# A routing stage rebuilt from 32-row strips in a graph-attention and routed-attention kernel

## What was changed

The four gathers of a tile now write 32-row strips of one PSUM bank, with 32 columns of weights each, and three transposes follow a copy of that bank. The pooled rows come from `y_sb`, the mixing product, by weights `pool_w`, instead of from gathered sums and a product with the mixing weights. Context rows and pooled rows are kept in strips of a bank, the scatter contracts over one 32-row strip in plain fp32, and the graph logits are made in 64x64 halves. Since `y_sb` is read by TensorE first, VectorE masks it (`unrouted`) later.

```diff
 # VectorE
 def att_logits(g):
-    att = bank[ATT_BANK][:, :].rearrange("p (t m) -> p t m", t=T)
-    for i in range(2):
-        r = parts(i)
-        ins = nc.vector.tensor_tensor(att_v[r, :, :], att[r, :, i * L:(i + 1) * L], wide(sm(SHARED)[r]), ALU.add)
-    step(ins)
+    att = bank[ATT_BANK][:, 0:T * L].rearrange("p (t m) -> p t m", t=T)
+    step(nc.vector.tensor_tensor(att_v, att, wide(sm(SHARED)), ALU.add))
...
 def unrouted(g):
     dve.wait_ge(q["picks_ready"], g + 1)
     dve.wait_ge(q["hid_ready"], g + 1)
+    dve.wait_ge(q["pool_mm"], g + 1)
     for t in range(T):
         nc.vector.scalar_tensor_tensor(out=y_sb[:, t, 0:D], in0=y_sb[:, t, 0:D], ...)
-def pooled(g):       # four small ops: high and low parts of the gathered sums
...
 def row_take(g):
     dve.wait_ge(q["r_mm"], g + 1)
-    nc.vector.tensor_tensor(r_sb, bank[5][0:RR, 0:D], r_bias[:, :], ALU.add).then_inc(q["r_step"], 1)
-    dve.wait_ge(q["r_step"], 2 * g + 1)
-    nc.vector.tensor_copy(R_PARTS[0], r_sb).then_inc(q["r_step"], 1)
-    dve.wait_ge(q["r_step"], 2 * g + 2)
-    nc.vector.tensor_tensor(R_PARTS[1], r_sb, R_PARTS[0], ALU.subtract).then_inc(q["r_taken"], 1)
+    nc.vector.tensor_tensor(r_sb, bank[6][:, 0:D], r_bias[:, :], ALU.add).then_inc(q["r_taken"], 1)
...
 def both(a, b, nxt):
         lows((1, 2, 3), XT, "y_hi", "y_lo", a)
-        unrouted(b)
         x_stats(nxt)
         queries(b)
-        pooled(b)
+        unrouted(b)
         x_rows(nxt)
         masks(nxt)
         logits(b)
         probabilities(b)
 # ScalarE
 def sel_take(g):
+    act.wait_ge(q["selr_mm"], g + 1)
+    nc.scalar.copy(sel_rows[:, :], bank[7][:, 0:D]).then_inc(q["selr_taken"], 1)
     act.wait_ge(q["sel_mm"], g + 1)
-    nc.scalar.copy(sel_sb[:, :, :, :], ...)
+    nc.scalar.copy(selT[:, :, :, :], ...)
 # TensorE
 def att(g):
     for t in range(T):
         for c in range(C):
-            mm = nc.tensor.matmul(bank[ATT_BANK][:, tile(t)], t_f[:, c, tile(t)], xt_f[:, c, tile(t)], ...)
+            for i in range(2):
+                own = slice(t * P + i * L, t * P + (i + 1) * L)
+                mm = nc.tensor.matmul(bank[ATT_BANK][parts(i), t * L:(t + 1) * L], t_f[:, c, own], xt_f[:, c, own], ...)
 def gather(g):
-    for c in range(C):
-        for t in range(T):
-            at = (c * T + t) * SELW
-            mm = nc.tensor.matmul(bank[7][:, at:at + SELW], nh[:, t, tile(c)], gath[:, t, :], start=True, stop=True)
+    for t in range(T):
+        mm = nc.tensor.matmul(bank[7][strip(t), 0:D], scat[:, t, :], nh[:, t, :], start=True, stop=True)
+    mm.then_inc(q["selr_mm"], 1)
+def pooled_rows(g):
+    pe.wait_ge(q["bc_taken"], g + 1)
+    for t in range(T):
+        mm = nc.tensor.matmul(bank[6][strip(t), 0:D], pool_w[:, t, :], y_sb[:, t, 0:D], start=True, stop=False, ...)
+    mm.then_inc(q["pool_mm"], 1)
+def gather_t(g):
+    pe.wait_ge(q["selr_taken"], g + 1)
+    for c in range(C):
+        mm = nc.tensor.transpose(bank[7][:, tile(c)], sel_rows[:, tile(c)], ident)
     mm.then_inc(q["sel_mm"], 1)
-def pooled_rows(g):  # for each c, three products of POOL[a] and WMR[b] into bank 5
 def scatter_t(g):
-    for t in range(T):
-        mm = nc.tensor.transpose(bank[6][0:RR, tile(t)], scat[:, t, :], ident)
+    nc.tensor.transpose(bank[5][:, 0:P], scat[:, :, :].rearrange("p t s -> p (t s)"), ident)
 def context_rows(g):
     for c in range(C):
-        mm = nc.tensor.matmul(bank[5][0:GB * K, 0:D], ctxT[:, c, :], WO[:, c, :], start=False, ...)
+        for t in range(T):
+            mm = nc.tensor.matmul(bank[6][t * S:t * S + PICKS, 0:D], ctxT[:, c, t * PICKS:(t + 1) * PICKS], WO[:, c, :], start=False, ...)
 def scatter(g):
     for t in range(T):
-        out_t = bank[(7, 4, 5, 6)[t]][:, 0:D]
-        nc.tensor.matmul(out_t, scatT[:, t, :], R_PARTS[0], start=True, stop=False)
-        nc.tensor.matmul(out_t, scatT[:, t, :], R_PARTS[1], start=False, stop=True).then_inc(q["out_mm"], 1)
+        nc.tensor.matmul(bank[(7, 4, 5, 6)[t]][:, 0:D], scatT[strip(t), :], r_sb[strip(t), :], start=True, stop=True)...
 def both(a, b, nxt):
         first_g(a, (0,))
         gather(b)
+        pooled_rows(b)
         first_g(a, (1,))
+        gather_t(b)
+        first_g(a, (2,))
         picked_queries(b)
-        first_g(a, (2, 3))
+        first_g(a, (3,))
         attn_logits(b)
         ng(a, range(C))
-        pooled_rows(b)
         prob_t(b)
```

More of the change, by code:

```diff
@@ L39 @@
 WM = D + 2
[L40 to L45, removed]
+S = P // T
+PICKS = 2 * K
+ROW_POOL, ROW_BIAS, ROW_B1 = PICKS, PICKS + 2, PICKS + 3
 PRODUCTS = ((0, 0), (1, 0), (0, 1))
 COLUMNS = (X_VAR, X_RSTD, X1_VAR, HID_VAR, X1_RSTD, HID_RSTD, BOTH_RSTD, EXP_Z, SCORE, ROW_MAX, ROW_U, SHARED, PRIOR_SUM,
-           PRODUCT_SCALE, OTHERS_SCALE, F_SCALE, SCORE_SUM, RANK, UNROUTED, INV_SUM, WEIGHT, PASSED_SCORE, PASSED_SUM) = range(23)
+           PRODUCT_SCALE, OTHERS_SCALE, F_SCALE, SCORE_SUM, RANK, UNROUTED, INV_SUM) = range(20)
 def constants():
@@ L61, in constants @@
     iota = np.broadcast_to(np.arange(K), (P, K))
-    picked = np.broadcast_to(np.arange(RR) < GB * K, (P, RR))
-    bias = np.broadcast_to(np.arange(RR) == ROW_BIAS, (P, RR))
+    picked = np.broadcast_to(np.arange(P) % S < PICKS, (P, P))
+    bias = np.broadcast_to(np.arange(P) % S == ROW_BIAS, (P, P))
     return np.concatenate([ident, same, node, earlier, iota, picked, bias], axis=1).astype(np.float32)
@@ L114, in program @@
         mhalf = singles[:, 3:3 + T]
-        r_bias = sb("r_bias", [RR, D])
+        r_bias = sb("r_bias", [P, D])
         x1 = sb("x1", [P, T, D])
@@ L127, in program @@
         prob = kT[0:H * K, 0:GB * L].rearrange("p (b m) -> p b m", b=GB)
-        r_sb = kT[0:RR, 2 * GT:2 * GT + D]
-        scatT = NHT[1][0:RR, 0, :].rearrange("p (t n) -> p t n", t=T)
-        R_PARTS = [NHT[0][0:RR, i, 0:D] for i in range(2)]
+        r_sb = kT[:, 2 * GT:2 * GT + D]
         ctxT = sb("ctxT", [P, C, GB * K])
[L133 to L139, removed]
+        sel_rows = sb("sel_rows", [P, D])
+        selT = sb("selT", [P, C, T, S])
+        scat = sb("scat", [P, T, S])
+        pool_w = sb("pool_w", [P, T, S])
+        scatT = sb("scatT", [P, P])
         bc = sb("bc", [P, T, L])
@@ L150, in program @@
         small8 = sb("small8", [P, 3, 8])
-        passed = [sb("passed_high", [P, 2, T], F32R), sb("passed_low", [P, 2, T])]
         flat = lambda a: a[:, :, :].rearrange("p t d -> p (t d)")
@@ L158, in program @@
         o = C * P
[L159 to L162, removed]
+        b1_rows = kT[:, o:o + C * P].rearrange("p (c n) -> p c n", c=C)
+        o += C * P
+        bv_rows = kT[:, o:o + C * P].rearrange("p (c n) -> p c n", c=C)
+        o += C * P
         ones = kT[:, o:o + P]
         o += P
-        rowsel = kT[:, o:o + 2 * RR]
-        picked, biasrow = rowsel[:, 0:RR], rowsel[:, RR:2 * RR]
+        rowsel = kT[:, o:o + 2 * P]
+        picked, biasrow = rowsel[:, 0:P], rowsel[:, P:2 * P]
         bo_row, bm_row = (flat(a)[0:1, C * D:C * D + D] for a in (hid, nh))
@@ L257, in program @@
             q = {n: sem(n, c1) for n in (
-                "x_loaded adj_loaded x1_stored zeroed zeroed_pool "
+                "x_loaded adj_loaded x1_stored zeroed_pool "
                 "var_ready rstd_ready xn_ready xg_ready adj_read xt_mm xt_hi xt_lo xt_taken t_mm t_taken att_mm "
@@ L265, in program @@
                 "var1_ready rstd1_ready both_ready hid_ready nh_ready nht_mm nht_hi nht_lo wm_mm wm_taken k_mm k_taken z_exp score_diag bc_mm "
-                "bc_taken v_mm v_taken picks_ready y_ready sel_mm sel_taken pool_hi pool_lo q_mm q_taken lg_mm lg_taken lgexp "
-                "prob_ready pt_mm pt_taken pv_mm pv_taken pv_taken2 r_mm r_step r_taken st_mm st_taken out_mm h_ready "
+                "bc_taken v_mm v_taken picks_ready y_ready selr_mm selr_taken sel_mm sel_taken pool_mm q_mm q_taken lg_mm lg_taken lgexp "
+                "prob_ready pt_mm pt_taken pv_mm pv_taken pv_taken2 r_mm r_taken st_mm st_taken out_mm h_ready "
                 "gnn_small_loaded small_loaded w12_loaded w34_loaded kvm_loaded qo_loaded ones_set spread_made b1_spread wa_mm w3_mm "
@@ L278, in sm @@
                 return small[:, i, :]
-            NORM_STEPS, GNN_STEPS, ATTN_STEPS = 9, 19, 17
+            NORM_STEPS, GNN_STEPS, ATTN_STEPS = 9, 19, 14
             XT_BANK, T_BANK, ATT_BANK, X1_BANK = (3, 0, 1), (3, 0, 2), 1, (3, 0, 1, 2)
@@ L304, in program @@
                                (("g1", g1), ("b1", b1), ("bq", bq), ("bk", bk), ("bv", bv), ("wr", Wr))]
-                small_loads += [(rowsel, consts[:, CONST_W:CONST_W + 2 * RR]), (br_one, br), (bo_row, row(bo)), (bm_row, row(bm))]
+                small_loads += [(rowsel, consts[:, CONST_W:CONST_W + 2 * P]), (br_one, br), (bo_row, row(bo)), (bm_row, row(bm))]
                 GNN_SMALL, SMALL = 16 * len(gnn_small_loads), 16 * len(small_loads)
@@ L370, in _ @@
                         pool.dma_start(dst, src, allow_slow_non_contiguous=True).then_inc(q["small_loaded"], 16)
```

(98 more changed lines are left out.)

## The program it belongs to

```python
att = jnp.einsum('bnd,bmd->bnm', q, k) / 28.0            # graph layer, 64 x 64 for each graph
...
scores = sigmoid(einsum('bld,d->bl', normed, Wr) + br)
_, idx = top_k(-scores, k)                               # k = 10 of 64
q = normed @ Wq + bq                                     # used at the routed rows
logits = einsum('blhd,bmhd->bhlm', q, kk) / sqrt(dh)
attn_out = einsum('bhlm,bmhd->blhd', softmax(logits), v).reshape(b, l, d) @ Wo + bo
w = scores / (sum(scores, axis=1) + 1e-06)
pooled = einsum('bl,bld->bd', w, normed)                 # one row for each graph
mix_out = (normed + scores[..., None] * pooled[:, None, :]) @ Wm + bm
merged = where(attn_mask[..., None], attn_out, mix_out)
h = hidden_states + merged
ffn = gelu(_ln(h) @ W1 + bf1) @ W2 + bf2                 # the MLP: a phase of its own here
```

## The kernel as it stood

| what | value |
|---|---|
| median of three runs | 2028.71 us (2028.53 to 2029.05) |
| profiled execution | 2028.02 us, span 2026.2 us, granted clock 0.979 |
| busy: TensorE, VectorE, ScalarE, GpSimd | 98%, 65%, 28%, 7% of the span |
| a pass of the loop, spread to spread on TensorE | 590.62 to 658.34 us: 67.7 us |
| logits of the graph layer, 12 products (L1220) | 2.84 us from 643.00; the next product starts at 645.60 |
| scatter, 8 products (L1371, L1372) | from 634.14 to the next product at 635.55 |

### Its profile

One profiled execution on the slowest core, in us unless ns is written; L12 is line 12 of the kernel. 1 busy time (PEld: TensorE's weight loads), 2 busy tenths in 40 slices (PEclk: granted clock), 3 DMA queues, 4 the chain that ended last, 5 costly groups with the idle time before them and its releaser, 6 DMA issues. The chain is left out here.

```text
span 2026.2 us, 31432 instructions
## 1 busy us (share of the span) xinstructions
PE 1990.2 (98%) x11636; PEld 1834.8 (91%) x11636; DVE 1316.7 (65%) x3309; ACT 558.5 (28%) x1046; POOL 136.9 (7%) x131
## 2 busy tenths in 40 slices
PE   7899999999999999999999989999999999999999
PEld 5799999999999999999999879999999999999998
DVE  4878878887888788878875554444444444444443
ACT  2333333333333333333332321111111111111111
POOL 2101011101100110111010000000000000000000
PEclk8899999999999999999999789999999999999999
DMA  4101100110111011101100411111111111111110
GB/s 130 35 19 50 50 21 28 49 49 6 43 49 49 0 49 49 49 0 49 49 32 1 156 48 47 39 42 37 42 44 47 47 47 47 47 47 42 41 42 32
DMA packets 68786, 88.56 MB, mean 44 GB/s; under 512 B 14051, under 2 KB 68342, under 8 KB 68742
## 3 DMA queue, kind: packets, MB, share of 16 engines
q1 hardware_dynamic: 67058, 87.64, 12.9%
q0 software_dynamic: 336, 0.12, 0.1%
q10 hardware_dynamic: 1348, 0.21, 0.1%
HBM read 50.21 MB, written 37.75 MB: 43 GB/s over the span
## 5 line engine op out<-in xcount | busy, mean ns | idle before, releaser
L1715 PE MATMUL bank<-w2s,hid 128*128 128x384 f32 x2304 | 440.4, 339 | 0.0
L1715 PEld LDWEIGHTS bank<-w2s,hid 128*128 128x128 f32 x2304 | 406.7, 188 | 12.7 <-DVE hid L1640 0.5
L1638 DVE CAST hid<-kT 128x512 fp32r<-128x512 f32 x192 | 82.1, 428 | 430.6 <-ACT kT L1613 430.6
L1613 ACT ACTIVATE kT<-bank,hb 128x512 f32<-128x512 f32 x192 | 132.0, 688 | 666.8 <-PE bank L1703 666.8
L1703 PE MATMUL bank<-nht,w1s 128*128 128x512 f32 x864 | 214.8, 393 | 0.0
L1703 PEld LDWEIGHTS bank<-nht,w1s 128*128 128x128 f32 x864 | 161.4, 188 | 28.7
L1703 PE MATMUL bank<-wk,w1s 128*128 128x512 f32 x576 | 149.8, 397 | 0.0
L1640 DVE TENSOR_TENSOR hid<-kT,hid 128x512 fp32r<-128x512 f32 x192 | 133.0, 692 | 6.6
L1703 PEld LDWEIGHTS bank<-wk,w1s 128*128 128x128 f32 x576 | 107.3, 189 | 17.0
L1181 PE MATMUL bank<-wv,nht 128*128 128x384 f32 x576 | 118.5, 351 | 0.0
L1181 PE MATMUL bank<-w3t,xt 128*128 128x384 f32 x576 | 117.7, 355 | 0.1
(11 more groups left out here) (276 smaller groups left out, 3024.2 us busy)
## 6 DMA issues: line engine op xcount, KB each, us to landing
x_in<-in_x SPq DMA_DIRECT2D x16, 768.0 KB, 4.7
x_scratch<-x SPq DMA_DIRECT2D x16, 768.0 KB, 5.0
h_scratch<-y_sb SPq DMA_DIRECT2D x16, 768.0 KB, 3.6
hid<-h_scratch SPq DMA_DIRECT2D x16, 768.0 KB, 4.5
x<-x_scratch SPq DMA_DIRECT2D x16, 768.0 KB, 6.1
out<-y_sb SPq DMA_DIRECT2D x16, 768.0 KB, 3.6
raw_w<-in_L_gnn_W SPq DMA_DIRECT2D x4, 576.0 KB, 9.2
w_raw<-in_L_ffn_W SPq DMA_DIRECT2D x1, 2304.0 KB
```

The costliest lines, as they stand in the source:

```text
L1613: nc.scalar.activation(hid_f[:, m % R3, :], bank[4 + m % 2][:, :], ACT.Gelu, bias=hb[:, m:m + 1]).then_inc(mlp["gelu_done"], 1)
L1638: nc.vector.tensor_copy(HID[0][:, m % R3, :], hid_f[:, m % R3, :]).then_inc(mlp["h_hi"], 1)
L1715: mm = nc.tensor.matmul(bank[t][:, 0:D], HID[a][:, k % R3, ts], W2S[b][:, k, :], start=(k == 0 and i == 0), stop=(k == FC - 1 and i == 2))
```

## Timing with the edit

New time over old: 1.0035, so close to no change.

The changed kernel takes 2036.62 us (median of six runs, 2033.09 to 2039.47); the kernel before takes 2029.22 us in the same comparison. The ratio is 1.0035, 95% interval 1.0022 to 1.0049: a little slower. The profiled execution took 2033.25 us, span 2031.4 us. TensorE's busy time fell from 1990.2 to 1947.3 us: it does 43 us less and ends 5 us later.

A forecast was written before the change was run, and what follows sets the result against it. TensorE, 98% busy, was taken to bound the kernel; 4 to 5 us saved a pass mostly return as a wait, leaving 0.6 us less to 1.2 us more over 15 passes: 2033 us, range 2012 to 2062.

The forecast's parts named there:

- slower the likeliest outcome: Whole kernel: chance 0.50 slower, 0.37 faster, 0.13 within 0.2%.
- The strips on TensorE: Four strips side by side: gather from 2.75 to 0.7 us, pooled rows 1.82 to 0.7, scatter 1.4 to 0.7.
- All changed products together: TensorE products with strips and halved logits, less 0.3 us for more transposes: 4 to 5 us saved of 67.7 a pass.
- mode changes: TensorE, at changes of tile mode: a loss counted in each pass without its own size; the skill says the engine drains.
- The saved work: Queries to probabilities: the chain takes about 13.1 us, TensorE has about 9.7 us of work, so it stands some 3.3 us.
- A pass: Each of 15 passes: after savings, losses and mode changes, between 0.6 us less and 1.2 us more.
- from the scatter to the next gather: Part of the pass before the gather: about 1.5 us saved at best.
- from the gather to the end of the queries: Part of the pass between gather and queries: 0.6 us lost.
- from there to the transposes: Chain from queries to probabilities, with the masking of y_sb moved into it: 0.6 us lost.

## Afterwards

### Why the prediction was right

The forecast was 2033 us, within 2012 to 2062, with slower the likeliest outcome; the changed kernel took 2036.6 us, the kernel before 2029.2.

**The main cause.** The change is slower because the masking of the mixing rows moved behind the queries, into the chain on which TensorE waits for the probabilities. With the masking put ahead of the queries again in the loop alone, and all strips kept, the kernel took 2000.4 us: 36 us less than as changed and 29 us less than before. Over 14 passes that is 33.6 us. Unused products put into TensorE's wait, with the masking left late, gave 13.9 of them back, since the clock no longer fell; the other 19.8 us went only with the masking's place. The same move of the masking, made alone in the kernel before, cost 26 us (2055.9); in the traces 19.5 us of the difference lie in these 14 passes.

**The strips on TensorE were forecast to take 0.7 us a group of four, side by side.** Measured, from start to the next group's start: gather 0.67 us, pooled rows 0.76, scatter 0.86; the three groups of context rows 2.06 together; the logits in halves 1.55 instead of 2.60 us. All changed products together take 4.4 us a pass less, in the forecast 4 to 5. No run has one strip product alone; by the context products before (1.93 us for three) it would take an estimated 0.64 us, so the four gathers, strips of columns, gain 3.8 times, and the four products of the scatter, strips of rows, 3.0 times. The Trainium skill, "TensorE: Matmul & The Clock Gate", Measured speedup vs the span model, gives 3.07 times for four row strips; the scatter agrees. The strips also have a price at both ends. The first gather starts 0.27 us after the product ahead of it, where such products follow each other at 0.17; the context rows, the scatter and the halves show the same 0.09 us more. The product behind the pooled rows starts 0.42 us after the last of them, where the strips' own rounds follow at 0.30. At some 0.2 us for each of the four places with strips that is an estimated 0.8 us a pass, which the forecast named without a size ("mode changes"). The Trainium skill, "TensorEngine Tiling (Array Packing)", Key Properties, says that a change of mode drains the engine; the trace shows the price, not its reason.

**The saved work was forecast to come back as a wait of 3.3 us for the probabilities.** It did, at 2.53 us. From the end of the picked queries to the transposes of the probabilities a pass takes 12.47 us (12.53 before), where 13.1 were forecast: the masking ran 2.95 us there, more than the 2.20 that it took in its old place, but the scaling of x behind it 1.64 instead of 3.15 us. Two things opened the wait, the late masking and the work taken from TensorE. With the masking early again 1.12 us of it remain, as the pooled rows (1.82 us) and half of the graph products behind the queries (3.39 to 1.81 us) no longer fill TensorE's time there.

**A pass was forecast between 0.6 us less and 1.2 us more.** A pass without a fall of the clock takes 67.40 us instead of 67.73: 1.15 less from the scatter to the next gather (1.5 at best was forecast), 0.78 more from the gather to the end of the queries (0.6), 0.06 less from there to the transposes, where 0.6 more was forecast, and 0.11 more from them to the scatter. The mean over 14 passes is 68.39 against 68.29, 0.1 more.

**Two terms were missing from the sum, and the close number is in part luck.** The first is the clock. Behind the 2.53 us wait it fell from 2.4 to 1.2 GHz in 9 of 14 passes, at some 1.5 us each. The kernel before had such falls in 5 of 14 passes, 1.56 us each, always behind its gather of 22 columns; no kernel with strips shows one there. The second is the closing pass, the one behind the loop for the last group, of which the forecast said nothing. It lost 6.1 us: the load that waits for the masking, and W2's load behind it, went out 10.9 us later in the pass, VectorE came late to the probabilities, TensorE waited 9.54 us, and the contexts ran at half clock (5.38 us instead of 2.88). With the masking early in the closing pass alone the kernel took 2029.0 us, and this pass 2.8 us less. The late masking thus has a part in it; the rest is not shown. The clock may be much of it: with the late masking put into the loop of the kernel before alone, the closing pass, unedited, took 4.2 us more, at a granted clock of 0.64, as in the changed kernel, against 0.71 before. In the two profiled runs the 14 passes without their falls give 4.6 us back, where the middle of the forecast loses some 4; more falls than before cost 5.9 us, and all that lies outside these passes 3.9 us. These sum to 5.2 us, near the forecast, by terms that were not in it.

**Left open.** The MLP, which is unchanged, took 2.2 us more in the profiled run; 0.6 of it are its first 18 products, at a lower clock. The other 1.6 us belong to the change, but how is not shown: from the 19th product on the MLP takes 822.1 to 822.3 us in each of the four kernels with strips, and 820.8 in the two without. Nor is it traced why the number of passes with a fall of the clock differs from run to run.

### What to carry to other kernels

When a change moves an operation on an engine that isn't the bottleneck, look between which two hand-overs it lands: 2 to 3 us of VectorE work fitted into idle time ahead of the queries, and cost 36 us over 15 passes behind them. Work taken off TensorE between a hand-over and its answer was no gain here but opened a wait, and the wait cost again as a lower clock on the products behind it. Go over the pass outside the loop as well: there one operation held back the load of the next phase's weights by 10.9 us.

### What the runs showed that was not expected

- Unused work made a kernel faster: three added products a pass, 16 us less, because the granted clock stayed at 2.4 GHz behind the wait.
- Waits of 0.6 and 1.1 us in every pass left the clock at 1.00; the wait of 2.53 us brought it to 0.50 in 9 of 14 passes of the same code, and not in the other 5.
- The clock also fell with TensorE busy all the time: to 0.52 behind 24 records of 22 columns, in 5 of 14 passes of the kernel before, and in none of the passes with strips there.
- Four plain fp32 products with 32 columns of weights each take 0.67 us together, hardly more than one with 80 columns (0.64 us); going into strips and out of them costs about 0.1 us each way.
